# Graph layer with residual blocks: one Ln of 1024 columns in place of two of 512

## What was changed

In the short form the two half Ln of a turn are replaced by one over all 1024 columns, which waits for both Exp and raises `s_log` by 2. VectorE's waits are unchanged, so its first half waits until that one Ln is done. The number of Exp, matmuls and VectorE instructions is unchanged.

```diff
@@ softplus(i, s, q, short) on ScalarE
                 one = expb[:, s - 2:s - 1] if s > 2 and short else 1.0
+                if short:
+                    act.wait_ge(s_exp, 2 * n + 2)
+                    nc.scalar.activation(t[:, q, :], e[:, q, :], ACT.Ln, bias=one).then_inc(s_log, 2)
+                    return
                 for h in range(2):
                     act.wait_ge(s_exp, 2 * n + h + 1)
                     nc.scalar.activation(t[:, q, h * HALF:(h + 1) * HALF], e[:, q, h * HALF:(h + 1) * HALF],
```

## The program it belongs to

```python
def ssp(x):
    return jax.nn.softplus(x) - LN2
xa = ssp(x)
g = rbf @ W_k2f
xi = ssp(xa @ W_i + b_i)
xj_feat = ssp(xa @ W_j + b_j)
xj = jax.ops.segment_sum(g * xj_feat[idx_j], idx_i, num_segments=n_atoms)
m = xi + xj
for l in range(W_res1.shape[0]):            # 3 blocks
    y = ssp(m)
    m = m + (ssp(y @ W_res1[l] + b_res1[l]) @ W_res2[l] + b_res2[l])
m = ssp(m)
x = _layernorm(x + u * x + (m @ W_out + b_out), axis=-1)
```

## The kernel as it stood

| what | value |
|---|---|
| time, median of 3 | 2408.11 us (2405.28 to 2408.7) |
| span of the profiled execution | 2422.8 us |
| ACT (ScalarE) busy | 2011.3 us (83%) |
| PE (TensorE) busy | 2031.6 us (84%) |
| DVE (VectorE) busy | 1712.8 us (71%) |
| chain that ended last | ACT 36%, PE 19%, issue 7%, DVE 2% of the span |
| L637, Exp, mean of one | 658 ns |
| L642, Ln, mean of one | 772 ns |
| L816, VectorE's half into `ug`, mean of one | 686 ns |
| granted TensorE clock, 1500 to 2400 us | 1.00 |

### Profiler output for the unedited kernel

One profiled execution on the slowest core, in us unless ns is written; L12 is line 12 of the kernel. 1 busy time (PEld: TensorE's weight loads), 2 busy tenths in 40 slices (PEclk: granted clock), 3 DMA queues, 4 the chain that ended last, 5 costly groups with the idle time before them and its releaser, 6 DMA issues.

```text
span 2422.8 us, 40512 instructions
## 1 busy us (share of the span) xinstructions
PE 2031.6 (84%) x9092; PEld 1235.6 (51%) x9187; DVE 1712.8 (71%) x4297; ACT 2011.3 (83%) x3726; POOL 1771.1 (73%) x1931
## 2 busy tenths in 40 slices
PE   2338888888878769999999999999999999999995
PEld 1337778888877634444444444444444444444442
DVE  2236676666766547777777788877777777777885
ACT  1236777777776569999999999999999999999995
POOL 3027777777777648888888788888888888888876
PEclk8679998899998889999999999999999999999998
DMA  9988787777887733333333333333333333333331
GB/s 341 425 333 210 207 215 208 205 196 209 213 210 196 178 110 131 128 128 128 127 138 133 135 139 137 132 139 139 139 139 139 135 130 127 128 126 133 139 130 61
DMA packets 160414, 406.44 MB, mean 168 GB/s; under 512 B 43848, under 2 KB 71246, under 8 KB 155790
## 3 DMA queue, kind: packets, MB, share of 16 engines
q1 hardware_dynamic: 125902, 380.55, 43.6%
q0 software_dynamic: 34496, 25.72, 7.8%
HBM read 238.69 MB, written 167.51 MB: 168 GB/s over the span
## 4 chain that ended last, share of the span: by engine, by line
ACT 36%; PE 19%; issue 7%; DVE 2%; POOL 1%; ACTq 1%; POOLq 0%; DVEq 0%
ACT e L637 19%; ACT t L642 17%; PE ps L1033 8%; PE ps L1042 7%; PE ps L1022 4%; DVE uf L816 1%; ACTq L635 1%; POOL z L506 0%; POOL xj_nat L485 0%; POOL rstd L495 0%; POOL message_sums L459 0%; DVE z L841 0%; DVE stats L850 0%; DVE mv L859 0%; POOLq L76 0%
## 5 line engine op out<-in xcount | busy, mean ns | idle before, releaser
L1033 PE MATMUL ps<-ug,w 128*128 128x512 f32 x2352 | 1160.5, 616 | 96.2 <-DVE ug L816 96.1
L816 DVE SCALAR_TENSOR_TENSOR ug<-t,ps 128x512 f32<-128x512 f32 x1176 | 763.7, 686 | 239.6 <-ACT t L642 220.1
L637 ACT ACTIVATE e<-ps 128x512 f32<-128x512 f32 x1372 | 796.7, 658 | 67.5 <-PE ps L1022 36.6
L642 ACT ACTIVATE t<-e,expb 128x512 f32<-128x512 f32 x1176 | 813.0, 772 | 0.0
L1033 PEld LDWEIGHTS ps<-ug,w 128*128 128x128 f32 x2352 | 393.7, 189 | 793.1 <-DVE ug L816 643.5
L459 POOL DMA_INDIRECT message_sums<-comb,rows x196 | 314.8, 1606 | 196.9 <-issue 139.0
L485 POOL TENSOR_TENSOR xj_nat<-xj_nat,xi_nat 128x1024 f32<-128x1024 f32 x98 | 231.8, 2366 | 255.1 <-DMA xi_nat<-atom_layer_results 249.8
L506 POOL TENSOR_SCALAR z<-z,rstd,shift 128x128 f32<-128x128 f32 x784 | 338.1, 448 | 20.8 <-POOL shift L501 20.8
L567 ACT ACTIVATE e<-ps 128x512 f32<-128x512 f32 x196 | 117.6, 600 | 241.1 <-PE ps L928 174.7
L729 DVE SCALAR_TENSOR_TENSOR z<-t,ps 128x512 f32<-128x512 f32 x196 | 134.5, 686 | 205.7 <-ACT t L574 154.4
L437 POOL DMA_INDIRECT xe<-in_x_dram,dst_now x196 | 194.9, 994 | 87.4 <-issue 44.7
(11 more groups left out here) (96 smaller groups left out, 2232.1 us busy)
## 6 DMA issues: line engine op xcount, KB each, us to landing
x_nat<-in_x_dram SPq DMA_DIRECT2D x196, 512.0 KB
message_sums<-start_rows SPq DMA_DIRECT2D x36, 1408.0 KB
atom_layer_results<-z SPq DMA_DIRECT2D x98, 512.0 KB
xi_nat<-atom_layer_results SPq DMA_DIRECT2D x98, 512.0 KB, 4.5
xj_nat<-message_sums SPq DMA_DIRECT2D x98, 512.0 KB, 3.5
out_dram<-z SPq DMA_DIRECT2D x98, 512.0 KB, 2.6
srow<-in_src_dram SPq DMA_DIRECT2D x48, 256.0 KB
attr<-in_edge_attr_dram SPq DMA_DIRECT2D x48, 128.0 KB
```

Source lines behind the costliest of these rows:

```text
L637: nc.scalar.activation(e[:, q, h * HALF:(h + 1) * HALF], ps[:, lo + h, :], ACT.Exp, **kw).then_inc(s_exp, 1)
L642: nc.scalar.activation(t[:, q, h * HALF:(h + 1) * HALF], e[:, q, h * HALF:(h + 1) * HALF], ACT.Ln, bias=one).then_inc(s_log, 1)
L816: nc.vector.scalar_tensor_tensor(out=target[:, q, half], in0=t[:, q, half], scalar=CAP, in1=ps[:, lo + h, :], op0=ALU.min, op1=ALU.max).th ...
L1033: nc.tensor.matmul(ps[:, lo + h, :], w, ug[:, q, h * HALF:(h + 1) * HALF], start=bool(s % 2), stop=True, skip_group_check=not s % 2).then_ ...
```

## A guess before measuring

The prediction took one chain's loop of 4.56 us, shared by two turns, as the bound: 2.28 us per turn against 2.18. 686 turns at 0.10 us gave 67 us more, so 2475 us, range 2430 to 2520 us.

## Measured

Change in run time: +3.9%.

The kernel with one long Ln takes 2501.72 us (2500.76 to 2506.52, 4 runs), the kernel before 2408.4 us (2405.28 to 2412.41, 4 runs) beside it: a ratio of 1.0387, 95% interval 1.0373 to 1.0401. It is slower by 93 us, clear of the spread of the runs. The prediction named 2475 us and a range of 2430 to 2520 us.

The account below looks back on a forecast made before the run.

Parts of the forecast that it names:

- ScalarE sets the pace before, in turns of 2.18 us: Residual stage, kernel before: two Exp and two Ln per turn, 2.18 us, without idle time; TensorE needs 1.98 us.
- The round trip (loop) becomes the limit: Residual stage: VectorE's first half waits for all of Ln, so the limit moves from ScalarE to the chain's loop.
- The loop takes 4.56 us: One chain's loop: matmuls 1.98, second Exp 0.60, Ln 1.12, VectorE's first half 0.69, plus steps; two turns share it.
- ScalarE gains 0.04 us per turn: ScalarE's turn: the long Ln ends 1.17 us behind the second Exp, where the pair was put at 1.21.
- the time of about 2381 us: Other side: shorter loop steps or earlier matmuls keep ScalarE the limit, 0.04 us less per turn; faster given 0.09.
- 686 turns at 0.10 us, 67 us: Residual stage: each turn grows from 2.18 to 2.28 us, over 14 turns in each of 49 iterations.

## Looking back

### Why the kernel became slower, and where the prediction was right and wrong

The main cause is the late handover to VectorE. A turn is one stage of one 1024-column tile (a chain), and two chains take turns. With two half Ln, VectorE starts on the first half while ScalarE does the second, and TensorE has its input before the pair is done. With one Ln nothing is handed on until all 1024 columns are. A chain's round trip (two matmul halves 2.00, second Exp 0.61, Ln 1.16, VectorE's first half 0.70, steps 0.16) is then 4.63 us, more than the 4.38 us that two turns took. In a kernel with both half Ln kept, in which VectorE's first half only waited for the second Ln, the round trip was 4.62 us and the kernel 1.032 times as long (78 us), against 1.0387 (93 us) for the change.

The rival is ScalarE's own sequence, since the long Ln must wait for the second Exp. With two half Ln and this wait alone the kernel lost 86 us, with turns of 2.34 us. But one long Ln in place of the two brings ScalarE's own turn back to 2.21 us, below the 2.315 us of the round trip shared by two turns. So with the long Ln the round trip is the limit of the steady turns: when TensorE's matmuls were cut by a quarter, the turns of the kernel with the long Ln fell from 2.315 us on average to 2.21 us.

- *ScalarE sets the pace before, in turns of 2.18 us.* Right. In the kernel before with matmuls cut by a quarter (the second half 256 columns in place of 512) the steady turns stayed at 2.19 us.
- *The round trip (loop) becomes the limit.* Right for the steady turns. With the matmuls cut by a quarter, the long Ln cost 42 us against two half Ln with the same cut, where it costs 93 us with full matmuls; in the steady turns alone the cost fell from 1.02 to 0.17 us per iteration.
- *The loop takes 4.56 us.* Mis-sized by 0.07: the long Ln took 1.15 to 1.16 us and not 1.12, and the step from Exp to Ln 0.08 us (0.02 + 0.02 + 0.05 less rounding), not 0.05. The 1.12 came from Exp's columns at 0.81 ns each; Ln with the bias column went from 708 ns, the shortest of 512 columns, to 1148 ns for 1024, 0.86 ns per column.
- *ScalarE gains 0.04 us per turn.* Wrong. Where ScalarE alone sets the pace, a turn with the long Ln is 2.21 to 2.22 us, against 2.18: it loses 0.03 us. The same two terms did it, the long Ln (0.04 us longer than summed) and the step before it (0.03 us). Making Ln wait for both Exp, with two Ln kept, made a turn 2.34 us and the kernel 1.0351 times as long; one Ln instead of two returned 0.12 of the 0.15 us. So the saving meant for the busiest engine never came. Nor did the time of about 2381 us that was named for the case that the matmuls end sooner: with matmuls cut by a quarter the long Ln was still 42 us slower than the two (2419 against 2377 us).
- *686 turns at 0.10 us, 67 us.* Too small by 26 us (686 times 0.10 is 69 and not 67, which makes 2 of them). The loss isn't even over the turns. The 9 steady turns of an iteration lost 1.02 us where the sum had 0.9, about 6 us in 49 iterations. The 5 turns at the border of two iterations, where TensorE has transposes and output products besides, lost 0.88 us where it had 0.5, about 19 us. There, from the Exp that waits for TensorE to the next matmul it takes 2.61 us in place of 1.98: the later handover is paid once at its full size, and the prediction had no term for it. Together 1.90 us in 49 iterations are the 93 us. With both half Ln kept and VectorE alone waiting longer, the border lost 0.75 of the 0.88 us, and this step was 2.59 us; what makes the rest was not tried. With 4.63 us in place of 4.56 the prediction's sum would give 686 times 0.125, 86 us, which comes near the measured loss in part by luck, as it spreads evenly what isn't even.

The Trainium skill, page "ScalarE: Activation LUTs", section "What ACT_TABLE_LOAD costs", states 280 ns plus 0.833 ns per element for an ACTIVATE with its bias from a column, 93 ns less with an immediate bias, and about 93 ns of overlap between neighbours. By that the long Ln is 1133 ns and the one at s = 2, whose bias is the constant 1.0, 1039 ns, as an estimate; the trace has 1148 and 1057 ns, within 2%, and 91 ns between the two. For the half Ln the estimate is 707 ns, and the shortest in the trace is 708. The overlap agrees too: behind a long Ln of 1.15 us that starts at 1562.65, the next Exp starts at 1563.71, 0.09 us before its end.

### What to carry to other kernels

Joining two halves of an instruction saves one fixed cost on its engine, and takes away the point at which the next engine could start. Before joining, add up the round trip of one tile through all engines with the later handover, and compare it with the number of tiles in flight times the turn of the busiest engine; here 4.63 us against 4.38. Don't add the costs of two new waits that bear on different limits: here they were 78 and 86 us each alone, and 93 us in the change. Where another engine sets the pace for a stretch, look for the delay there once at full size; here it was 0.63 us per iteration, on top of what the steady turns lost.

### What the runs showed of the hardware

- In these traces an instruction of ScalarE that waits for its own predecessor gives up their overlap. Two Exp in a row take 1.06 us in all where one takes 0.60, and the half Ln behind an Exp that it doesn't need starts 0.16 us before that Exp ends. When it does need it, it starts 0.02 to 0.03 us after that end, or 0.08 us behind it where a wait instruction of its own stands between (`ACTq L641`, 0.02 us). That instruction stands in the traces of the kernels with the long Ln alone, whose one Ln raises its semaphore by 2, where each half Ln raises it by 1; whether that brings it was not tried.
- Here a loop longer than two turns of ScalarE didn't stretch both turns alike: with the long Ln they alternate between 2.22 and 2.41 us in a steady pattern, and with late handover alone between 2.19 and 2.42 us (Exp pairs at 1560.77, 1562.96 and 1565.38). An average over the turns hides which one waits.
